# First stage of a fused decoder: another order of loads, queries, value products and key-value products

### What does this kernel compute?

```python
# linear attention, 16 heads of 32
q, k, v = (_heads(x @ w.T + b) for w, b in ((q_w, q_b), (k_w, k_b), (v_w, v_b)))
qp, kp = elu(q) + 1.0, elu(k) + 1.0
kv = einsum('bhsd,bhse->bhde', kp, v)
z = einsum('bhsd,bhd->bhs', qp, kp.sum(axis=2))[..., None]
out = (einsum('bhsd,bhde->bhse', qp, kv) / (z + EPS)) ... @ o_w.T + o_b
# x1 = layernorm(x + out)

# scan over the context, 512 channels, 16 states, gated by x1
u = silu(causal_conv(einsum('bld,ed->bel', ctx, in_proj_w)) + conv_b)
dt_low, Bm, Cm = split(einsum('bdl,ed->bel', u, x_proj_w))
dt = softplus(dt_low @ dt_proj_w + dt_b)
state = state * exp(dt * A) + (dt * u) * B        # step by step along the sequence
y = (C . state + D * u) * silu(x1)
# x2 = layernorm(x1 + y)
```

### What was edited?

The opening: loads are issued by first use (w_in, context, the small columns, x, ...) and each has a semaphore of its own, which the first user waits for. The first batch's queries leave the opening and are made in its scan, at the places where the other batches make theirs. The small projection and the step sizes come ahead of the first three value products. VectorE's constants (selection rows, D's diagonal) come after its convolutions.

In every scan: the fourth value product goes to unit 0, ahead of the transposes of the gated output of the batch before, whose second half moves from unit 1 to unit 2 (with the norms that follow it); key product 0 goes to unit 1; the fourth queries go from unit 14 to 13; the key-value products, all at unit 13 before, are parted into units 14 and 15; normalisers' transposes and the turning of x move by one unit or so.

```diff
-        list0(*[("in", 0, n) for n in range(KI)], *[("x", 0, k) for k in range(KD)], *[("q", 0, n) for n in range(KD)],
-              ("v", 0, 0), ("v", 0, 1), ("v", 0, 2), ("xdbl", 0), *[("dt", 0, n) for n in range(KI)])
+        list0(*[("in", 0, n) for n in range(KI)], *[("x", 0, k) for k in range(KD)], ("xdbl", 0),
+              *[("dt", 0, n) for n in range(KI)], ("v", 0, 0), ("v", 0, 1), ("v", 0, 2))
         for c in range(B):
             more = c + 1 < B
+            list0(("v", c, 3))
             if c:
-                list0(*[("yt", c - 1, t) for t in range(NT)])
-            list0(("v", c, 3), ("k", c, 0), ("k", c, 1), ("k", c, 2))
+                list0(("yt", c - 1, 0), ("yt", c - 1, 1))
+            list0(("k", c, 0))
+            if c:
+                list0(("yt", c - 1, 2), ("yt", c - 1, 3))
+            list0(("k", c, 1), ("k", c, 2))
...
-                if c:
-                    list0(("q", c, n - 1))
-            list0(("kv", c, 0), ("kv", c, 1))
-            if c:
-                list0(("q", c, 3))
+                list0(("q", c, n - 1))
+            list0(("q", c, 3), ("kv", c, 0))
             if more:
-                list0(("x", c + 1, 0), ("x", c + 1, 1), ("xdbl", c + 1))
+                list0(("x", c + 1, 0))
+            list0(("kv", c, 1))
+            if more:
+                list0(("xdbl", c + 1), ("x", c + 1, 1))
...
         # loads, SyncE
-            for dst, name in ((w_in, "w_in"), (wq, "wq"), (w_xp, "w_xp"), (wk, "wk"), (wv, "wv"), (wo, "wo")):
-                sp.dma_start(dst[:], io[name].rearrange("(k p) n -> p k n", p=P)).then_inc(stage_loaded[0], 16)
...
-            load_ctx0(0)
-            load_x(0, 0, x_in)
+            load_w(w_in, "w_in", w_in_loaded)
+            load_ctx0(0)
+            load_w(cw, "conv_w", columns_loaded)
+            for dst, name in ((qb, "q_b"), (cb, "conv_b"), (dtb, "dt_b"), (Dc, "D")):
+                sp.dma_start(dst[:], io[name]).then_inc(columns_loaded, 16)
+            load_w(A, "A_log", columns_loaded)
+            sp.dma_start(ident[:], io["c_ident"]).then_inc(ident_loaded, 16)
+            load_x(0, 0, x_in)
+            load_w(w_xp, "w_xp", dt_loaded)
...
+            load_w(wv, "wv", wv_loaded)
+            load_w(wk, "wk", wk_loaded)
...
+            load_w(wq, "wq", wq_loaded)
+            load_w(wo, "wo", wo0_loaded)
...
         # TensorE
-            pe.wait_ge(consts_in, START + 48)
-            pe.wait_ge(stored, STORED0)
-            pe.wait_ge(ones_set, START + 1)
-            pe.wait_ge(stage_loaded[0], START + L0[0])
+            pe.wait_ge(w_in_loaded, START + 16)
...
             for et in range(KI):
                 in_project(0, et)
+            pe.wait_ge(ident_loaded, START + 16)
             for k in range(KD):
                 turn_x(0, k)
-            for n in range(KD):
-                queries(0, n)
-            pe.wait_ge(rows_ready, START + 1)
-            for t in range(3):
-                values(0, t)
+            pe.wait_ge(dt_loaded, START + 32)
             in_xdbl(0)
             for et in range(KI):
                 in_dt(0, et)
+            pe.wait_ge(rows_ready, START + 1)
+            pe.wait_ge(wv_loaded, START + 16)
+            for t in range(3):
+                values(0, t)
             pe.wait_ge(D_ready, START + KI)
...
                 for U in range(NU):
-                    if U in (0, 1) and c:
-                        turn_gated(c - 1, 2 * U)
-                        turn_gated(c - 1, 2 * U + 1)
+                    if U == 0:
+                        values(c, 3)
+                    if U in (0, 2) and c:
+                        turn_gated(c - 1, U)
+                        turn_gated(c - 1, U + 1)
...
                     if U == 1:
-                        values(c, 3)
-                    if U in (2, 3, 4):
+                        keys(c, 0)
+                    if U in (3, 4):
                         keys(c, U - 2)
...
-                    if U in (8, 10, 12, 14) and c:
+                    if U in (8, 10, 12):
                         queries(c, (U - 8) // 2)
                     if U == 13:
-                        keys_values(c)
-                    if U == 15 and more:
-                        turn_x(c + 1, 0)
-                        turn_x(c + 1, 1)
+                        queries(c, 3)
+                    if U == 14:
+                        keys_values(c, 0, (0, 1, 2))
+                        if more:
+                            turn_x(c + 1, 0)
+                    if U == 15:
+                        keys_values(c, 1, (3,))
                     if U == 16 and more:
                         in_xdbl(c + 1)
+                        turn_x(c + 1, 1)
...
-                    if U == 18:
+                    if U == 19:
                         turn_normalisers(c)
...
         # ScalarE
-            query(0, 0)
-            query(0, 1)
             gate_u(0)
-            query(0, 2)
-            query(0, 3)
-            for t in range(3):
-                value(0, t)
+            act.wait_ge(rows_loaded, START + 48)
+            act.activation(rows[:, :], rows_in[0:6, :], ACT.Copy).then_inc(rows_hi, 1)
             copy_xdbl(0)
...
             logs(0)
+            value(0, 0)
+            value(0, 1)
...
         # VectorE
             for et in range(KI):
                 conv(0, et)
-            for n in range(KD):
-                query(0, n)
+            dve.wait_ge(ident_loaded, START + 16)
...
+            dve.wait_ge(consts_in, START + 32)
             for m in range(2):
                 minus_rest(0, m)
...
                     if U == 2 and c:
                         last_gated(c - 1, 0)
+                        last_gated(c - 1, 1)
+                    if U == 3 and c:
                         first_gated(c - 1, 2)
-                        last_gated(c - 1, 1)
                         first_gated(c - 1, 3)
-                    if U == 3 and c:
+                    if U == 4 and c:
                         last_gated(c - 1, 2)
                         last_gated(c - 1, 3)
...
-                    if U == 14:
-                        for g in range(4):
+                    if U == 15:
+                        for g in range(3):
                             key_value(c, g)
-                    if U == 17:
+                    if U == 16:
+                        key_value(c, 3)
+                    if U == 18:
                         normalise(c)
```

More of the change, by code:

```diff
@@ L298, in build @@
         one_e = kp
-        ctx_loaded = sem("ctx_loaded")
+        ctx_loaded = sem("ctx_loaded"); w_in_loaded = sem("w_in_loaded"); columns_loaded = sem("columns_loaded")
+        dt_loaded = sem("dt_loaded"); wq_loaded = sem("wq_loaded"); wv_loaded = sem("wv_loaded"); wk_loaded = sem("wk_loaded")
+        wo0_loaded = sem("wo0_loaded"); rows_loaded = sem("rows_loaded"); ident_loaded = sem("ident_loaded")
         A_exp = sem("A_exp"); A_neg = sem("A_neg"); ones_column = sem("ones_column")
@@ L457, in weights, with load_ctx0, load_w @@
                 sp.dma_start(dst[:], src.rearrange("(k p) n -> p k n", p=P)).then_inc(stage_loaded[n], 16)
-            for dst, name in ((ident, "c_ident"), (blockmask, "c_block"), (hmask, "c_hmask")):
-                sp.dma_start(dst[:], io[name]).then_inc(consts_in, 16)
+            def load_ctx0(c):
+                sp.dma_start(ctxT[:, :, :], io["ctxT"][bass.ds(c, 1), :, :].rearrange("a (k p) s -> p (a k) s", p=P))\
+                    .then_inc(ctx_loaded, 16)
+            def load_w(dst, name, loaded):
+                sp.dma_start(dst[:], io[name].rearrange("(k p) n -> p k n", p=P)).then_inc(loaded, 16)
             def load_x(c, p, src):
@@ L464, in load_x @@
                     .then_inc(x_loaded[p], 16)
-            for dst, name in ((w_in, "w_in"), (wq, "wq"), (w_xp, "w_xp"), (wk, "wk"), (wv, "wv"), (wo, "wo")):
-                sp.dma_start(dst[:], io[name].rearrange("(k p) n -> p k n", p=P)).then_inc(stage_loaded[0], 16)
-            sp.dma_start(w_dt[:], io["w_dt"]).then_inc(stage_loaded[0], 16)
+            load_w(w_in, "w_in", w_in_loaded)
+            load_ctx0(0)
+            load_w(cw, "conv_w", columns_loaded)
             for dst, name in ((qb, "q_b"), (cb, "conv_b"), (dtb, "dt_b"), (Dc, "D")):
-                sp.dma_start(dst[:], io[name]).then_inc(stage_loaded[0], 16)
-            for n, name in enumerate(("k_b", "v_b", "o_b")):
[L473 to L479, removed]
-            load_ctx0(0)
-            load_x(0, 0, x_in)
+                sp.dma_start(dst[:], io[name]).then_inc(columns_loaded, 16)
[3 more added lines that the diff above has]
+            load_w(w_xp, "w_xp", dt_loaded)
+            sp.dma_start(w_dt[:], io["w_dt"]).then_inc(dt_loaded, 16)
+            for n, name in enumerate(("k_b", "v_b", "o_b")):
+                sp.dma_start(rows_in[2 * n:2 * n + 2, :], io[name].partition_broadcast(2)).then_inc(rows_loaded, 16)
+            load_w(wv, "wv", wv_loaded)
+            load_w(wk, "wk", wk_loaded)
```

(90 more changed lines are left out.)

### Where does the old version spend its time?

How to read it: one execution, slowest core, us unless ns; L and a number is a source line. 1 busy time by engine, 2 the same in 40 slices (tenths; PEclk the granted TensorE clock), 3 DMA queues, 4 the chain that set the end, 5 groups by cost and what they waited for, 6 DMA issues and landing times.

```text
span 2911.4 us, 29344 instructions
## 1 busy us (share of the span) xinstructions
PE 2611.9 (90%) x9682; PEld 1654.5 (57%) x9682; DVE 2034.1 (70%) x4017; ACT 1170.5 (40%) x2107; POOL 648.6 (22%) x569
## 2 busy tenths in 40 slices
PE   6678898899879789799989999999999998999998
PEld 2233343434357655466666665766666664588886
DVE  2689888899975377688867888588857886222332
ACT  2444453454343221355544555355535554021111
POOL 0445445455501155211101110111101110000000
PEclk9889999999989999899999999999999999999999
DMA  3111112111221201333323223322223214300000
GB/s 114 55 55 65 57 46 79 45 49 67 77 75 59 94 29 64 118 100 103 117 84 107 79 78 89 118 83 74 84 87 112 73 55 136 102 1 29 29 15 15
DMA packets 90785, 212.46 MB, mean 73 GB/s; under 512 B 9990, under 2 KB 34822, under 8 KB 86540
## 3 DMA queue, kind: packets, MB, share of 16 engines
q1 hardware_dynamic: 81324, 178.26, 18.9%
q0 software_dynamic: 5472, 21.01, 1.9%
q10 hardware_dynamic: 3840, 11.34, 1.1%
HBM read 164.11 MB, written 46.47 MB: 72 GB/s over the span
## 4 chain that ended last, share of the span: by engine, by line
PE 59%; DVE 25%; issue 7%; POOL 4%; ACT 3%; DMA 1%; SPq 0%; DVEq 0%; POOLq 0%; ACTq 0%
PE bank L644 19%; PE bank L977 8%; DVE h L1688 5%; PE bank L1045 3%; PE bank L1117 3%; PE bank L1118 3%; PE bank L1121 3%; PE bank L852 2%; DVE val L1947 2%; PE bank L853 2%; PE bank L1103 2%; DVE sm L2041 2%; DVE val L1955 2%; PE bank L1093 2%; PE bank L1146 1%
## 5 line engine op out<-in xcount | busy, mean ns | idle before, releaser
L2130 POOL TENSOR_TENSOR h<-du,Bb 128x1024 f32<-128x1024 f32 x128 | 310.2, 2425 | 259.4 <-DVE h L1693 247.4
L1688 DVE TENSOR_TENSOR_SCAN h<-bank,h 128x512 f32<-128x512 f32 x256 | 299.4, 1206 | 17.6 <-ACT bank L1286 10.1
L1464 ACT ACTIVATE p<-bank,sm,rq 128x512 f32<-128x512 f32 x256 | 199.1, 778 | 243.2 <-DVE sm L2045 243.2
L1286 ACT ACTIVATE bank<-dt,A 128x512 f32<-128x512 f32 x256 | 174.8, 690 | 298.2 <-DVE h L1688 295.8
L2208 POOL TENSOR_TENSOR rq<-rq,mhalf 128x4 f32<-128x4 f32 x64 | 69.4, 1084 | 796.2 <-DVE rq L1999 796.2
L644 PE MATMUL bank<-pT,v 128*128 128x512 f32 x512 | 237.4, 607 | 2.7 <-ACT pT L1173 2.7
L259 POOL TENSOR_SCALAR rstd<-mv 128x1 f32<-128x1 f32 x96 | 29.1, 303 | 943.2 <-DVE mv L253 943.2
L644 PE MATMUL bank<-kr,q 128*128 128x512 f32 x512 | 232.8, 597 | 0.0
L852 PE MATMUL bank<-h,ident 128*128 128x512 f32 x256 | 150.1, 670 | 78.7 <-DVE h L1693 78.2
L977 PE MATMUL bank<-x_hi,wxq_s 128*128 128x512 f32 x512 | 189.1, 451 | 6.5 <-DVE x_lo L2020 6.5
L1955 DVE COPY_PREDICATED val<-msk,val 128x258 f32<-128x258 int32 x448 | 173.7, 450 | 28.2 <-DVE val L1955 0.5
(11 more groups left out here) (239 smaller groups left out, 5562.1 us busy)
## 6 DMA issues: line engine op xcount, KB each, us to landing
wxq_s<-wq_dram SPq DMA_DIRECT2D x48, 512.0 KB, 4.4
Bb<-bc_dram SPq DMA_DIRECT2D x32, 512.0 KB, 3.6
Cb<-bc_dram SPq DMA_DIRECT2D x32, 512.0 KB, 3.6
x_dram<-xo POOLq DMA_DIRECT2D x16, 1024.0 KB, 4.7
xc<-x_dram SPq DMA_DIRECT2D x16, 1024.0 KB, 5.3
woh<-in_Wo SPq DMA_DIRECT2D x64, 256.0 KB, 2.7
wxv_s<-wkv_dram SPq DMA_DIRECT2D x12, 1024.0 KB, 5.3
wxk_s<-wkv_dram SPq DMA_DIRECT2D x12, 1024.0 KB, 7.4
```

What stands on the lines that cost most here:

```text
L1464: act.activation(p4[:, t, :], bank[4 + t][:, :], ACT.Exp, bias=sm4[:, 4 + t:5 + t], scale=rq[:, hh % 2, 1, t:t + 1], accum_out=sm4[:, 8 + ...
L1688: dve.tensor_tensor_scan(h[:, s, n, :], bank[2 + n][:, :], h[:, s, n, :], 0.0, ALU.mult, ALU.add).then_inc(scanned, 1)
L2130: pool.tensor_tensor(h[:, G % HR, :, :], du[:, et:et + 1, :].to_broadcast([P, 2, S]), Bb[:, w % 2, :, :], ALU.mult).then_inc(dBu_ready, 1)
```

### What were the times without the change?

| | |
|---|---|
| time, median of 3 runs | 2912.79 us (2911.94 to 2918.62) |
| the profiled execution | 2913.45 us, its span 2911.4 us |
| busy over the span | TensorE 90%, VectorE 70%, ScalarE 40%, GpSimd 22% |
| chain that ended last | TensorE 59%, VectorE 25%, no visible wait 7%, GpSimd 4%, ScalarE 3% |
| first scan of batch 0 starts | 97.39 us |
| last work of the first stage | about 818 us |

### What did the forecast say?

It took a serial opening chain, then VectorE and TensorE taking turns in the scans, to bound the kernel. Opening 34, first scan 2 and batches 1 to 3 12 us sum to 48 less: 2864 us, between 2848 and 2882.

### What happened to the run time?

Faster: a run takes 1.7% less time than it did.

The kernel after took 2867.51 us (median of 4 runs, 2859.0 to 2869.41), beside 2915.28 us of the kernel before (4 runs) in the same comparison: a ratio of 0.9832 (95% interval 0.9819 to 0.9844), 47.8 us less. The profiled execution took 2869.41 us, its span 2867.7 us.

What follows compares the result with a forecast made beforehand.

Steps and rivals of the forecast that it cites:

- Loads by first use: Opening: w_in and context loaded first, context in at about 7 to 8 us, convolutions some 12 us earlier.
- Queries and values off the opening's chain: Opening: queries (14 us) and about 11 us of value products leave the chain, u's gating returns at about 3 us.
- The queries in the first scan: First scan: 14 us of queries mostly fit TensorE's gaps; with the fourth value product's 4 us, net gain 0 to 4, say 2.
- The fourth value product: Scans: moves into TensorE's hole, gives back about 4 us in the first scan and 4 each in batches 1 to 3.
- The strongest way to a slower kernel: Units 14 to 17: TensorE waits 12 to 15 us per batch; with late column load about 2925 us; chance of slower 0.02.

### Why was the prediction right, and which terms were off?

The prediction said 48 us less, 2864 us; measured were 47.8 us less, 2867.5 us. The main cause of the gain is the shorter opening: the first scan instruction starts at 64.0 us instead of 97.4, 33.4 of the 46.3 us by which the last scan comes earlier. The kernel with the new opening and the old order in every scan took 2873.5 us against 2912.4 us of the kernel before, and its last scan came 29.6 us earlier. The other 13.0 us were gained in the four scans, nearly all by the new start of each scan, where the fourth value product comes first. The mechanisms were as forecast, but that the sum fits to a microsecond is luck. The early loads gained 2.9 us more than forecast and the rest of the opening 3.5 us less, and the stages that the change leaves alone differ by more than that from kernel to kernel (2098.4 to 2109.7 us).

**Loads by first use.** The prediction said that the convolutions start some 12 us earlier. They started 14.9 us earlier (10.05 us instead of 24.96), since the context was there at 6.26 us, and the small columns in time. Only the size was a little off. With the loads alone put back in the old order, the first scan started 15.8 us later and the kernel took 2882.0 us.

**Queries and values off the opening's chain.** The prediction took 14 us of queries and 11 us of value products off and put 3 us of gating back: 22 us. The traces give 33.4 - 14.9 = 18.5 us. The two kinds of products were 26.2 us of the chain (40.80 to 67.03 us in the kernel before; the value products alone 12.1 of them), 1.2 more than forecast. What came back was more as well. The gating takes 3.9 us, because ScalarE first loads its function table (1.28 us). The small projection takes 6.06 us instead of 3.63. From its copy to the first scan it is 28.8 us instead of 26.7; of these 2.1 us more, 1.28 are a second table load, now on the chain ahead of the exponentials. The turns of x end 0.7 us sooner. In sum that is 26.2 + 0.7 - 3.9 - 2.4 - 2.1 = 18.5 us; the prediction had no term for the 2.4 and the 2.1.

The longer projection is TensorE's clock. After 4.60 us of idle time it ran at the lower of the two levels (1.2 instead of 2.4 GHz); before, with queries and values right ahead of it, it did not. With idle places of the opening filled by products that nobody reads, it took 3.60 us and the first scan came 2.7 us sooner, while the 28.8 us behind it stayed. The Trainium skill, "TensorE: Matmul & The Clock Gate", section "What's actually happening", states that the throttled state is the default and that activity releases it. The projection's durations agree; in the same filled kernel, 17 us in its first batch at a granted clock of 0.50, in which TensorE was busy 17.00 of 17.00 us, do not.

**The queries in the first scan.** The prediction let them cost about 2 us there. No cost shows: in the kernel with the new opening alone, batch 0 took 177.4 us with them, as before without them. With the new order, taking them out again made batch 0 longer, 179.5 us instead of 175.7. TensorE had idle time in those units: without the queries it was busy 35.65 of 54.5 us, at a mean granted clock of 0.84; with them 42.38 of 50 us, at 1.00. Whole batches are a rough measure here, as batch 0 varied from 175.7 to 182.3 us with the same code in it.

**The fourth value product.** The prediction gave it about 4 us in each batch, because it fills the time in which TensorE waits for VectorE's gating. The kernel with the old start of the scans (the value product behind the gated transposes, these and the first key product at their old units) took 2.5, 5.0, 3.0 and 1.2 us more in the four batches, 11.7 us in all of the 13.0 gained in the scans. Between the two kernels with the key-value products together the same start is worth more, 17.0 us (scans of 709.8 and 692.8 us). How much of it is the value product and how much the key product and the transposes was not parted. In batch 0, which has no gated output ahead of it, the product is made before the first scan; by its sixth unit the kernel after is 4.2 us ahead of the kernel before, as the prediction had it, and at its end 1.7 us. That the last batch gains little may be because it has no next batch to prepare, so that TensorE has less to do there; this was not tested.

**The parted key-value products.** The strongest way to a slower kernel was that their order makes TensorE wait where it has no slack, 12 to 15 us in each batch. In batch 1 such a wait is there, 2.21 us before the second part, and it is repaid: with the products together again the last scan started at 757.8 us instead of 758.0. The parting frees VectorE early (its wait for the normalisers falls from 19.9 to 5.9 us over the stage), and the same time comes back as waits for ScalarE's exponentials (10.5 to 24.8 us), since TensorE is busy nearly throughout these units (34.90 of 35.5 us in batch 1). With the old start of the scans the kernel with the parting was 4.2 us shorter in its scans than the one without; with the new start it was 1.0 us longer. Batches 1 to 3 scatter by up to 1.6 us each with the same code, so neither is clear.

**What is left open.** The first stage's gain of 46.3 us and the measured 47.8 us differ by less than the later stages vary. Why the clock falls for 17 us late in batch 0 (from about unit 21 to 23) in two kernels, and for at most 7 us near there in the others, is not known. That the value products now stand behind the small projection was not undone by itself.

### What carries over to other kernels?

Read an opening as one chain: ask for each step whether something that needs it waits, put loads in the order of first use with a semaphore each, and move all that only a later stage reads into that stage's gaps. Ask also what the work taken off the chain had hidden: here two table loads of ScalarE and a projection at TensorE's lower clock came onto it. Work of an engine that others pace is best put where it waits for them, as the value product here; a wait taken from another engine where this one is hardly ever idle came back as a different wait. In this kernel TensorE's work behind idle time had to be counted at the lower clock, and work moved into its half-empty time cost nothing.

### What did the runs show of the hardware that was not expected?

TensorE without the first batch's queries was slower through the same units than with them: the units from about 6 to 16 took 54.4 us at a mean granted clock of 0.84, against 50.1 us at 1.00. More work made the stretch shorter. The kernel before, without them too, took 52.5 us, and all six kernels with them 49.7 to 50.1.

Busy time alone does not bring the full clock back at once: in the kernel with the filled opening and in the one with the old loads TensorE worked 17.00 of 17.00 us at a granted clock of 0.50 and 0.51. That made batch 0 6.6 us longer than in the kernel after and ate the 2.7 us that the filled opening had won.

The unchanged later stages took 2098.4 to 2109.7 us in eight profiles, and the two ends go with 152.8 and 177.8 us at the lower clock. A change of a few microseconds in the first stage is better read from where a known instruction starts than from the whole time.
